# Layer two's query stage and feed-forward moved, tile by tile, beside the gathered rows of an earlier tile

## Chip, cores, metric

One NeuronCore of a Trainium2 chip runs the whole program. The metric is the device time of one execution in microseconds (us). The engines are named as in the profile: PE is TensorE (PEld its weight loads), DVE is VectorE, ACT is ScalarE, POOL is GpSimd and SP is SyncE, which only issues DMAs here.

## What is computed

Three parts follow one another on 1250 nodes with 512 channels: a two-layer relational graph network and a two-layer attention network that both read the normalised input, and a layer that gathers 64 rows for each node from a table of 65536 rows. Cut to what matters here (one layer of the attention network, and the gathering layer):

```python
# attention network, layer i (HEADS 8, DIM_HEAD 64, 256 random features, MULT 4)
y = layernorm(x, ln1_g[i], ln1_b[i])
q, k, v = y @ Wq[i] + bq[i], y @ Wk[i] + bk[i], y @ Wv[i] + bv[i]      # by heads
qp = ratio * (exp(q_dash - q_diag - max(q_dash)) + eps)                  # query features
kp = ratio * (exp(k_dash - k_diag - max(k_dash)) + eps)                  # key features
ctx = einsum('bhnm,bhnd->bhmd', kp, v)
o = einsum('bhmd,bhnm,bhn->bhnd', ctx, qp, 1.0 / einsum('bhnm,bhm->bhn', qp, kp.sum(axis=2)))
x = x + o @ Wo[i] + bo[i]
x = x + gelu(layernorm(x, ln2_g[i], ln2_b[i]) @ W1[i] + b1[i]) @ W2[i] + b2[i]

# gathering layer, on xn = layernorm(x0 + graph + attention)
q = (xn @ Wq + bq).reshape(-1, 8, 128)
s1t, i1 = top_k(q[..., :64] . keys[:, 0], 8)     # of 256
s2t, i2 = top_k(q[..., 64:] . keys[:, 1], 8)
scores, best = top_k((s1t[:, None] + s2t[None]).reshape(64), 8)
indices = take(i1 * 256 + i2, best)              # 8 heads x 8 = 64 rows a node
vals = relu(einsum('bd,bhkd->bhk', xn, w_down[indices])) * softmax(scores)
out = x + einsum('bhk,bhkd->bd', vals, w_up[indices])
```

## The kernel before, in words

The nodes lie in ten tiles of 125 rows; `h` in SBUF holds the residual stream of all ten. All is float32. Each engine runs a program of its own, in the order in which it is written, and waits on semaphores by hand; a wait holds up all that stands behind it on that engine. DMAs go out from SP, from ACT and, for the indirect ones, from POOL.

The program's last part, from about 1270 us on, is layer two of the attention network and the gathering layer:

- `attn1_*` (queries, keys, values of all tiles), `attn2_*` (key features and the context), and then `attn3_*`, the query stage: 40 units, four for each tile and two heads for each unit. For a unit PE makes the features (L801), DVE their maximum (L716, L718), ACT the exponentials (L750), PE turns them (L819), DVE copies them out (L728), PE multiplies them with the context (L830); once a tile, the result is normalised (L701, L703), turned (L785), multiplied with `Wo` (L793) and added to `h` (L708, L710), with the statistics of the next layer norm (L736, L740).
- `mem_*` does all the rest. The feed-forward runs on pairs of tiles, 250 columns at a time, cut into "halves" (half a pair's hidden units; `half`, `pieces`): L1306 is the first matrix, L1316 the second, L1413 the Gelu on ACT. Before any row is gathered, PE runs halves 0 and 1, six pieces of half 2, the query projection and the key scores of tile 0 (`front`: L1252, L1260, L1274), and then the rest of half 2; DVE does `finish` (residual, layer norm) of the first pair and the search `top` (L1497 to L1563) of tile 0; `behind` (L1339, L1344) spreads its indices over 128 partitions.
- Then comes the loop over ten tiles and, in each, 64 slots. One slot is 32 nodes times four rows: POOL issues an indirect DMA (L1229) that gathers 128 rows of 4 KB (`w_down` and `w_up` side by side) into one of 12 places of a ring; DVE multiplies and sums the first half of each row (`dot`, L1613), ACT spreads the weight on a 128x32 diagonal (`diag`, L1449), PE adds the second half of the rows to its accumulator (`row`, L1326) in column group `s % 4` of the array, 32 columns each. When PE is through with a row, its place is free for the gather twelve slots on. Two rows are done at a time (`late`), one slot behind.
- Beside the slots of tile t each engine takes steps of other work at fixed slot numbers: `front`, `top` and `behind` of tile t+1 (`TURN_AT`, `QUERY_AT`, `SCORE_AT`, `SEARCH_AT`, `SPREAD_AT`), and half t+3 of the feed-forward (`HALF_AT`), so tiles 0 to 6 have a half beside them and tiles 7 to 9 none.

Further up, layer one of the graph network reads `xn` back from DRAM tile by tile (`gx`, loaded by SP at L983, turned on PE at L1025).

Of the kernel before, what the change touches and what calls it, by code (L numbers as in the profile page):

```python
# [12 lines left out]

# [7 lines left out]
U32 = mybir.dt.uint32  # L21
# [6 lines left out]
P = 125  # L28
# [16 lines left out]
SLOTS = PKH * TOPK  # L45
RING = 12
# [4 lines left out]
def build(nc, a, out):  # L51
    with ExitStack() as ctx:
# [14 lines left out]
        res_d = dram("res_d", [NODES, DIM])  # L67
        adj_zero, adj_b_zero = (x[0:CELLS, :].rearrange("(z p f w) o -> z p f (w o)", z=5, p=P, f=4) for x in (adj, adj_b))
# [8 lines left out]
        h = sb("h", [P, TILES, DIM])  # L77
# [22 lines left out]
        def view(region, at, shape, parts=128):  # L100
# [6 lines left out]
            if len(shape) == 3:  # L107
# [7 lines left out]
        c_bqf = cols[:, 48:56]  # L115
        b_v, b_o = (biasb[:, i, :] for i in range(2))
# [46 lines left out]
        wsel = view(stage, 2024, [DRING, WIDE])  # L163
        selx = view(stage, 2280, [4, 128], P)
        mask = stage[:, 2792:2792 + WIDE]
        xrep = view(wflat, 6144, [4, DIM])
        res_p = view(stage, 3024, [2, DIM], P)
# [4 lines left out]
        mvm = small[:, 0:4].rearrange("p (j s) -> p j s", j=2)  # L172
# [41 lines left out]
        s_att = sem("att_loaded")  # L214

# [17 lines left out]
        def rsqrt(dve, s, n, src, c0, w, row=0):  # L233
# [8 lines left out]
            for _ in range(4):  # L242
# [9 lines left out]
            return n  # L252
        RSQ = 18
# [21 lines left out]
        CONSTS = 9 + 2  # L275
# [421 lines left out]
        def attn3_dve(dve, l):  # L697
# [14 lines left out]
            for n in range(UNITS + 10):  # L712
# [16 lines left out]
                if n >= 4 and n % 2 == 0 and (n - 4) // 4 < TILES:  # L729
                    normalize((n - 4) // 4, (n - 4) % 4 // 2)  # L730
# [1005 lines left out]
```

## Time and profile before

| | us |
|---|---|
| median of 3 runs | 2681.03 (2672.0 to 2681.23) |
| the profiled execution, its own time | 2680.9 |
| its span, first to last instruction | 2679.1 |
| PE busy / DVE / ACT / POOL in the span | 2393.2 / 1459.6 / 678.2 / 1048.9 |
| mean granted TensorE clock | 0.947 of full speed |

A busy share of the whole span says little, since the parts have different limits; the rows further down are read by stretch. PE's durations overlap, because matrix products are pipelined: what one costs is the distance to the start of the next. A float32 product is two instructions in the trace.

### The profile page before, as it was taken

What the parts mean: (1) busy time and instruction counts of PE and PEld (TensorE: products, weight loads), DVE (VectorE), ACT (ScalarE), POOL (GpSimd) and SP (SyncE); (2) the same over time, 40 slices, a digit from 0 to 9 for tenths busy, and PEclk for the clock granted to TensorE, in tenths of its full rate; (3) what the DMA queues carried; (4) which work ended last, traced back from release to release, by engine and by line L of the source; (5) the groups of instructions that cost most, each with busy time, mean ns of one, the idle gap of its engine ahead of it and who ended that gap; (6) DMA issues with size and microseconds to landing.
All of it is one profiled execution on the core that took longest, in us unless ns stands there. A gap on an engine that the chain in (4) does not pass through costs nothing.

```text
span 2679.1 us, 27581 instructions
## 1 busy us (share of the span) xinstructions
PE 2393.2 (89%) x9500; PEld 1232.9 (46%) x9500; DVE 1459.6 (54%) x3793; ACT 678.2 (25%) x1687; POOL 1048.9 (39%) x885
## 2 busy tenths in 40 slices
PE   3999989999799999999999999798998998896765
PEld 2666656666344444444665656443333333332210
DVE  3764665644666500001234651467767787687775
ACT  1346231121110001000336322123323333332322
POOL 0047877771111100000000000076766766776775
PEclk9999989999899999999999999899999999998866
DMA  9944234549566630332000500099999998999998
GB/s 302 277 104 118 15 80 110 127 111 215 181 185 184 166 76 0 107 102 86 5 1 3 175 1 8 10 361 341 377 347 349 374 374 326 369 374 351 394 405 340
DMA packets 235969, 524.42 MB, mean 196 GB/s; under 512 B 99362, under 2 KB 99737, under 8 KB 231675
## 3 DMA queue, kind: packets, MB, share of 16 engines
q0 software_dynamic: 170032, 379.99, 41.8%
q1 hardware_dynamic: 57477, 137.07, 16.8%
q10 hardware_dynamic: 8330, 5.71, 0.7%
q8 instruction: 71, 1.16, 0.2%
q14 instruction: 59, 0.48, 0.1%
HBM read 489.51 MB, written 45.34 MB: 200 GB/s over the span
## 4 chain that ended last, share of the span: by engine, by line
PE 70%; DVE 14%; DMA 8%; POOL 4%; issue 3%; ACT 1%; SPq 0%; POOLq 0%; DVEq 0%; ACTq 0%
PE bank L1071 13%; PE bank L1326 6%; PE bank L1048 5%; PE bank L1306 5%; PE bank L906 4%; PE bank L917 4%; PE bank L1316 4%; PE bank L679 3%; PE bank L793 3%; PE bank L571 3%; PE bank L585 3%; PE bank L1058 3%; PE bank L578 3%; DMA qv<-in_L_ffn_rows,qv 2%; PE bank L611 2%
## 5 line engine op out<-in xcount | busy, mean ns | idle before, releaser
L1229 POOL DMA_INDIRECT qv<-in_L_ffn_rows,qv x269 | 276.2, 1027 | 929.4 <-DVE qv L1563 820.7
L1449 ACT ACTIVATE stage<-stage,qv 128x32 f32<-128x32 f32 x640 | 197.8, 320 | 467.3 <-DVE qv L1613 201.7
L285 POOL DMA_INDIRECT adj<-e_cnt,e_idx x80 | 168.1, 2101 | 211.2 <-issue 181.3
L1326 PE MATMUL bank<-qv,stage 128*32 128x512 f32 x538 | 189.8, 684 | 59.9 <-ACT stage L1449 41.6
L1613 DVE SCALAR_TENSOR_TENSOR qv<-qv,wreg 128x512 f32<-128x512 f32 x269 | 197.3, 745 | 55.7 <-DMA qv<-in_L_ffn_rows,qv 54.0
L1229 POOL DMA_INDIRECT ring_more<-in_L_ffn_rows,qv x159 | 165.8, 1043 | 59.8 <-issue 40.6
L285 POOL DMA_INDIRECT adj_b<-e_cnt,e_idx x80 | 166.6, 2082 | 50.8 <-issue 25.2
L1306 PE MATMUL bank<-stage,big 128*128 128x250 f32 x640 | 175.4, 401 | 7.5 <-ACT stage L1408 7.5
L1071 PE MATMUL bank<-big,wreg 125*125 125x512 f32 x400 | 172.0, 592 | 0.0
L1071 PE MATMUL bank<-big,qv 125*125 125x512 f32 x400 | 171.8, 592 | 0.0
L1316 PE MATMUL bank<-big 128*125 128x512 f32 x320 | 170.2, 625 | 0.0
L1306 PEld LDWEIGHTS bank<-stage,big 128*128 128x128 f32 x640 | 115.9, 194 | 109.2 <-issue 92.2
L879 DVE SCALAR_TENSOR_TENSOR qv<-wreg,att_b,qv 128x2048 f32<-128x2048 f32 x60 | 138.4, 2347 | 24.8 <-DMA wreg<-in_L_gnn_basis 22.0
L1326 PE MATMUL bank<-big,stage 128*32 128x512 f32 x212 | 129.0, 695 | 25.4 <-ACT stage L1449 15.3
L1132 DVE TENSOR_TENSOR big<-bank,big 125x512 f32<-125x512 f32 x20 | 13.8, 692 | 246.9 <-PE bank L1071 246.9
L1048 PE MATMUL bank<-qv,stage 128*125 128x512 f32 x320 | 146.9, 603 | 0.0
L1326 PE MATMUL bank<-ring_more,stage 128*32 128x512 f32 x318 | 126.9, 688 | 15.4 <-ACT stage L1449 15.1
L906 PE MATMUL bank<-stage,big 128*128 128x250 f32 x640 | 138.9, 377 | 1.2 <-ACT stage L938 1.2
L917 PE MATMUL bank<-big 128*125 128x512 f32 x320 | 139.0, 592 | 0.0
L1613 DVE SCALAR_TENSOR_TENSOR ring_more<-ring_more,qv,wreg 128x512 f32<-128x512 f32 x159 | 116.7, 744 | 29.3 <-DMA ring_more<-in_L_ffn_rows,qv 28.3
L906 PEld LDWEIGHTS bank<-stage,big 128*128 128x128 f32 x640 | 122.5, 192 | 20.1 <-issue 6.0
L1229 POOL DMA_INDIRECT big<-in_L_ffn_rows,qv x106 | 109.8, 1036 | 52.0 <-issue 26.2
(232 smaller groups left out, 4012.0 us busy)
## 6 DMA issues: line engine op xcount, KB each, us to landing
wreg<-in_L_gnn_basis SPq DMA_DIRECT2D x30, 1024.0 KB, 5.6
stage<-in_L_gnn_basis POOLq DMA_DIRECT2D x45, 512.0 KB, 4.5
big<-in_L_mix_W SPq DMA_DIRECT2D x4, 4096.0 KB
adj<-adj_b POOLq DMA_DIRECT2D x9, 1328.1 KB, 22.9
adj<-wreg SPq DMA_DIRECT2D x5, 2187.5 KB
adj_b<-wreg SPq DMA_DIRECT2D x5, 2187.5 KB
wreg<-adj SPq DMA_DIRECT2D x10, 1093.8 KB
qv<-adj SPq DMA_DIRECT2D x10, 1093.8 KB
```

What stands on the lines that cost most here:

```text
L285: nc.gpsimd.indirect_dma_start(out=(adj, adj_b)[g % 2], out_offset=bass.IndirectOffsetOnAxis(ap=e_idx[:, g:g + 1], axis=0), in_=e_cnt[:, g ...
L879: nc.vector.scalar_tensor_tensor(wrel[:, 0, r, :], wreg[:, n % BRING, :], att_b[:, 0, ds(i * BLOCKS + (r * BASES + n), 1)], wrel[:, 0, r, ...
L906: mm = nc.tensor.matmul(psum[F1_BANKS[n % 4]][:, 0:PT], w1_sb[:, k, 128 * n:128 * n + 128], y_t[:, k, :], start=(k == 0), stop=(k == KC - 1))
L917: mm = nc.tensor.matmul(psum[5 + j][0:P, :], act_t[:, k % HH, P * j:P * j + P], w2_sb[:, k, :], start=(k == 0), stop=(k == HC - 1))
L1048: mm = nc.tensor.matmul(psum[2 + 3 * j + r][0:P, :], gx_t[:, j, P * k:P * k + P], wrel[:, gl, r, 512 * k:512 * k + 512], start=(k == 0), s ...
L1071: mm = nc.tensor.matmul(psum[AGG_BANKS[j]][0:P, :], slabs[gl][:, j, c, :], zrel[:, c, :], start=(c == 0), stop=(c == COLT - 1))
L1229: nc.gpsimd.indirect_dma_start(out=ring[place(t, s)], out_offset=None, in_=a["L0_ffn_rows"], in_offset=bass.IndirectOffsetOnAxis(ap=slots_ ...
L1306: mm = nc.tensor.matmul(psum[F_BANKS[n % 2]][:, 0:PT], w1_sb[:, k, 128 * n:128 * n + 128], y_t[:, k, :], start=(k == 0), stop=(k == KC - 1))
L1316: mm = nc.tensor.matmul(psum[5 + j][0:P, :], act_t[:, k % HH, P * j:P * j + P], w2_sb[:, k, :], start=(k == 0), stop=(k == HC - 1))
L1326: nc.tensor.matmul(psum[7][WIDE * g:WIDE * g + WIDE, :], wsel[:, s % DRING, :], ring[place(t, s)][:, DIM:ROW], start=(s < 4), stop=(s >= S ...
L1449: nc.scalar.activation(wsel[:, s % DRING, :], mask, ACT.Relu, scale=inner[:, s:s + 1]).then_inc(p_diag, 1)
L1613: nc.vector.scalar_tensor_tensor(ring[place(t, s)][:, 0:DIM], ring[place(t, s)][:, 0:DIM], probs_of[t % 2][:, s:s + 1], xrep[:, s % 4, :], ...
```

## The change

1. The query stage of layer two runs ahead of the loop for tiles 0 and 1 alone (`PRE = 2`). That of tile T = 2 to 9 becomes steps `attend(T)` beside the slots of tile T-2, on one PSUM bank at a time; the copy of the turned features moves from DVE to ACT. The queries of these tiles are stored to DRAM (`q_d`) and come back one tile at a time.
2. The feed-forward runs a tile at a time (`mlp`, 125 columns) in place of halves of pairs: tiles 0 and 1 ahead of the loop, tile T = 2 to 9 behind its `attend` beside tile T-2. So tiles 0 to 7 have both beside them, tiles 8 and 9 none. Layer norms are taken by tile.
3. `late` waits for four rows and issues them together, one in each column group.
4. `h` keeps four tiles in SBUF; tiles 4 to 9 are stored to `h_d` in the graph network's first layer and loaded back one by one; the room takes three of the 12 places of the ring.
5. Start-up: the keys are turned behind the feed-forward of tile 0; three steps of the feed-forward of tile 1 stand between two heads' scores. The reciprocal root takes three Newton steps in place of four, throughout.

The core of the diff:

```diff
+PRE = 2
+HBUFS = 4
+ACTS = 4
...
+        h_d = dram("h_d", [NODES, DIM])
+        q_d = dram("q_d", [TILES, 128, KC * P])
...
-        ring = [region[0:128, at + ROW * n:at + ROW * n + ROW] for region, at, count in ((qv, 5056, 5), (ctx_flat, 0, 1), (stage, 4048, 1), (big, 18384, 2), (ring_more, 0, 3))
-                for n in range(count)]
+        ring = [region[0:128, at + ROW * n:at + ROW * n + ROW] for region, at, count in ((qv, 6528, 3), (big, 17408, 3), (ring_more, 0, 3))
+                for n in range(count)] + [hflat[:, HBUFS * DIM + ROW * n:HBUFS * DIM + ROW * n + ROW] for n in range(3)]
...
+        def q_stores_sp(sp):
+            sp.wait_ge(m["sq"], 2 * ADDS["sq"] + 4)
+            for T in range(PRE, TILES):
+                sp.dma_start(q_d[T].rearrange("p (c n) -> p c n", c=KC), q_t[:, :, P * T:P * T + P]).then_inc(s_q, 16)
...
+            if gl == 0:
+                sp.dma_start(tok(h_d)[:, HBUFS:TILES, :], h[:, HBUFS:TILES, :]).then_inc(s_h, 16)
...
-        HALF_AT = [11 + (k * 43) // PIECES for k in range(PIECES)]
...
+        MLP_AT = 28
+        LATE_PE = [0, 3, 3, 5, 6, 6, 8, 9, 9, 11, 12, 14, 17, 19, 20, 27] + [MLP_AT + n for n in range(2 * HC)]
+        LATE_DVE = [2, 5, 8, 10, 11, 16, 22, 22, 23, 24, 25, 25, 26, 26] + [61, 61, 62, 62, 63, 63, 63, 63, 63]
+        LATE_ACT = [2, 4, 5, 7, 8, 10, 11, 13, 18, 28] + [0] * HC
...
+                features(0)
+                yield
+                features(1)
+                yield
+                turn(0)
+                yield
+                product(0)
...
+                        for k in range(KC):
+                            mm = nc.tensor.matmul(psum[F_BANKS[n % 2]][:, 0:P], w1_sb[:, k, 128 * n:128 * n + 128], y1_t[:, k, :],
                                                   start=(k == 0), stop=(k == KC - 1))
...
-                if n >= 0 and n % 2:
+                if n >= 0 and n % 4 == 3:
                     pe.wait_ge(p_diag, n + 1)
-                    row((n - 1) // SLOTS, (n - 1) % SLOTS)
-                    row(n // SLOTS, n % SLOTS)
+                    for s in range(4):
+                        row(n // SLOTS, n % SLOTS - 3 + s)
...
-            for _ in half(0):
+            for _ in mlp(0):
                 pass
...
+            keys_turn()
+            second = mlp(1)
+            for _ in range(8):
+                next(second)
+            ahead = front(0)
+            for _ in range(1 + PKH):
+                next(ahead)
+            for _ in range(PKH):
+                next(ahead)
+                for _ in range(3):
+                    next(second, None)
```

How the order on the engines moves, at three places. In each list a name ahead of `<-` is what is written and the names behind it what is read; `x4` is so many in a row; line numbers are each kernel's own.

On PE, from the end of tile 0's feed-forward up to the first key scores, before (L1316 second matrix, L1292 turn, L1306 first matrix, L1252 and L1260 query, L1274 scores):

```order
L1316 MATMUL bank<-big 125x512 x6
L1292 MATMUL bank<-ident,stage 128x125 x8
L1306 MATMUL bank<-stage,big 128x250 x10
L1252 MATMUL bank<-ident,qv 128x125 x4
L1260 MATMUL bank<-qv,wreg 128x125 x32
L1274 MATMUL bank<-wreg,qv 125x256 x16
L1306 MATMUL bank<-stage,big 128x250 x2
L1316 MATMUL bank<-big 125x512
```

and now (L1429 second matrix, L1295 keys, L1410 turn, L1421 first matrix, L1305 and L1313 query, L1327 scores):

```order
L1429 MATMUL bank<-big,stage 125x512 x3
L1295 MATMUL bank<-ident,qv 128x128 x16
L1410 MATMUL bank<-ident,stage 128x125 x4
L1421 MATMUL bank<-stage,big 128x125 x12
...
L1305 MATMUL bank<-ident,qv 128x125 x4
L1313 MATMUL bank<-qv,wreg 128x125 x32
L1327 MATMUL bank<-wreg,qv 125x256 x2
L1429 MATMUL bank<-big,stage 125x512
L1421 MATMUL bank<-stage,big 128x125 x4
L1429 MATMUL bank<-big,stage 125x512
L1327 MATMUL bank<-wreg,qv 125x256 x2
```

The keys now stand behind the first feed-forward, and the scores of two heads have three feed-forward steps between them where the eight heads followed one another.

On PE in the loop, the first slots of tile 0, before (L1326 `row`):

```order
L1326 MATMUL bank<-qv,stage 32x512 x2
L1252 MATMUL bank<-ident,qv 128x125 x4
L1260 MATMUL bank<-qv,wreg 128x125 x4
L1326 MATMUL bank<-qv,stage 32x512 x2
L1260 MATMUL bank<-qv,wreg 128x125 x16
L1326 MATMUL bank<-qv,stage 32x512
L1326 MATMUL bank<-ctx_flat,stage 32x512
L1260 MATMUL bank<-qv,wreg 128x125 x12
```

and now (L1438 `row`; L1340 features, L1349 turn, L1361 product of the query stage):

```order
L1340 MATMUL bank<-projbd,qv 125x512
L1349 MATMUL bank<-ident,big 128x125 x4
L1313 MATMUL bank<-qv,wreg 128x125 x4
L1438 MATMUL bank<-qv,stage 32x512 x3
L1438 MATMUL bank<-big,stage 32x512
L1313 MATMUL bank<-qv,wreg 128x125 x8
L1361 MATMUL bank<-ctx_flat,stage 125x65 x4
L1313 MATMUL bank<-qv,wreg 128x125 x8
L1340 MATMUL bank<-projbd,qv 125x512
L1349 MATMUL bank<-ident,big 128x125 x4
L1313 MATMUL bank<-qv,wreg 128x125 x12
```

Four rows stand together, and between two such groups lie the whole query projection and two steps of the query stage.

On DVE in the loop, slots 2 to 11 of tile 0 now (L1788 `dot`, L1711 and L1713 the maximum of a unit, L1719 and L1721 normalising, L1627 search):

```order
L1788 SCALAR_TENSOR_TENSOR qv<-qv 128x512
L1711 TENSOR_REDUCE small<-bank 125x2
L1713 SCALAR_TENSOR_TENSOR small<-small 125x2
L1788 SCALAR_TENSOR_TENSOR big,qv<-big,qv 128x512 x3
L1711 TENSOR_REDUCE small<-bank 125x2
L1713 SCALAR_TENSOR_TENSOR small<-small 125x2
L1788 SCALAR_TENSOR_TENSOR ring_more,qv<-ring_more,qv 128x512 x3
...
L1719 RECIPROCAL small<-bank 125x4
L1721 TENSOR_TENSOR stage<-bank,small 125x256
L1788 SCALAR_TENSOR_TENSOR h,qv<-h,qv 128x512
L1627 MAX qv<-bank 125x8 x2
```

Before, only `dot` and the search stood there; the steps between them, each behind a wait for PE, are new on DVE in this place.

## Rows read from the trace of the kernel before

**Rows 1.** Stages: length, busy us (count) PE, PEld, DVE, ACT, POOL; clock; DMA share, GB/s.

```profile
1467.00:1607.00 140.00, 130.50 (x702) 85.62 (x701) 87.85 (x202) 39.97 (x93) 0.00 (x0) 0.99 0.25 85
1607.00:1739.00 132.00, 108.26 (x485) 72.71 (x484) 38.51 (x154) 22.81 (x48) 0.01 (x1) 0.90 0.02 8
1743.00:2415.00 672.00, 606.90 (x2796) 242.08 (x2796) 503.72 (x1663) 214.06 (x628) 472.87 (x455) 0.95 0.97 360
2415.00:2679.00 264.00, 174.16 (x728) 43.71 (x728) 186.06 (x574) 70.44 (x220) 183.13 (x183) 0.75 0.95 372
```

**Rows 2.** The same for tiles 2, 3 and 8 of the loop.

```profile
1932.00:2034.00 102.00, 90.22 (x402) 34.35 (x400) 75.43 (x249) 31.30 (x91) 73.12 (x70) 0.93 0.99 367
2034.00:2124.00 90.00, 83.36 (x400) 33.79 (x400) 67.29 (x224) 30.12 (x91) 63.55 (x59) 0.98 0.95 348
2502.00:2587.00 85.00, 59.37 (x300) 18.22 (x300) 68.66 (x221) 24.64 (x78) 65.03 (x66) 0.82 1.02 400
```

**Rows 3.** Who waited for whom, 1743 to 2415 us: total, times, longest.

```profile
DVE qv L1497 <- PE bank L1274: 95.1, 46, 10.1
POOL qv L1229 <- PE bank L1326: 33.0, 26, 3.0
```

**Rows 4.** The chain that ended last, inside the query stage: start, length, link.

```profile
1514.42 3.49 PE bank L793 x8
1527.72 3.49 PE bank L793 x8
```

**Rows 5.** Timeline of the start-up: start, length, engine, line, idle before.

```profile
1672.03 0.69 DVE L1582 TENSOR_TENSOR h<-bank,h 125x512 f32<-125x512 f32 x1 [55.94 <-PE bank L1316]
1683.63 7.41 PE L1260 MATMUL bank<-qv,wreg 128*128 128x125 f32 x64 [0.68 <-ACT qv L1426]
1690.97 0.70 PE L1274 MATMUL bank<-wreg,qv 64*125 64x256 f32 x4
1714.64 0.23 DVE L1506 CAST qv<-qv 125x128 f32<-125x128 uint32 x1
1723.48 0.22 DVE L1549 SCALAR_TENSOR_TENSOR qv<-qv 125x64 f32<-125x64 f32 x1
1737.39 0.75 PE L1344 MATMUL bank<-qv,stage 125*32 125x16 f32 x64
1738.98 1.04 POOL L1229 DMA_INDIRECT qv<-in_L_ffn_rows,qv  x1 [820.73 <-DVE qv L1563]
```

**Rows 6.** Timeline of PE in the loop, tile 2.

```profile
2000.21 1.02 PE L1316 MATMUL bank<-big 128*125 128x512 f32 x2
2001.16 1.05 PE L1326 MATMUL bank<-ring_more,stage 128*32 128x512 f32 x4
2002.15 1.11 PE L1306 MATMUL bank<-stage,big 128*128 128x250 f32 x4
2003.19 1.05 PE L1326 MATMUL bank<-qv,stage 128*32 128x512 f32 x4
```

**Rows 7.** Timeline of PE in layer two's keys: four column groups at once (L591).

```profile
1386.39 1.05 PE L591 MATMUL bank<-stage,headsel 128*32 128x250 f32 x16
1387.37 1.98 PE L611 MATMUL bank<-projbd,stage 128*125 128x512 f32 x4
```

**Rows 8.** DVE by line, query stage (1487 to 1580 us): busy us, mean ns.

```profile
L728 DVE TENSOR_SCALAR stage<-bank 128x500 f32<-128x500 f32 x28 | 18.8, 672 | 0.0
```

**Rows 9.** Timeline: one of DVE's steps in a reciprocal root.

```profile
1608.01 0.17 DVE L244 TENSOR_TENSOR rs<-rs 125x10 f32<-125x10 f32 x1
```

**Rows 10.** The page: `dot` by line (busy, mean ns).

```profile
L1613 DVE SCALAR_TENSOR_TENSOR qv<-qv,wreg 128x512 f32<-128x512 f32 x269 | 197.3, 745 | 55.7 <-DMA qv<-in_L_ffn_rows,qv 54.0
```

**Rows 11.** DMA issues of the loop: median us to landing.

```profile
ring_more<-in_L_ffn_rows,qv POOLq DMA_INDIRECT x159, 6.6
```

**Rows 12.** Timeline around the graph network's first `gx` tiles.

```profile
689.26 31.63 SPq L983 DMA_DIRECT2D stage<-xn_d  x4
708.41 0.59 PE L1025 MATMUL bank<-ident,stage 125*128 125x125 f32 x4
```

More of the change, by code:

```diff
@@ L14 @@
+import itertools
 from contextlib import ExitStack
@@ L1388, in mem_pe @@
                         next(ahead, None)
-                    for _ in range(HALF_AT.count(s)):
-                        next(beside, None)
+                    for _ in range(LATE_PE.count(s)):
+                        next(later, None)
                     late(t * SLOTS + s - LAG)
@@ L1393, in mem_pe @@
                     pass
-                for _ in beside:
+                for _ in later:
                     pass
@@ L1415, in half @@
-            def half(g):
-                i, low = g // 2, HH * (g % 2)
-                for what in pieces(g):
-                    if what[0] == "turn" and g % 2 == 0:
-                        scale(i)
-                    if what[0] == "f1b":
-                        gelu(i, low + what[1])
+                yield
+                for n in range(HC):
+                    act.wait_ge(f_f1_pe, HC * T + n + 1)
+                    nc.scalar.activation(a1_t[:, n % ACTS, :], psum[F_BANKS[n % 2]][:, 0:P], ACT.Gelu, bias=c_h1[:, n:n + 1]).then_inc(f_f1, 1)
@@ L1460, in mem_act @@
             biased(0, 1)
-            for _ in third:
+            for _ in second:
                 pass
@@ L1467, in mem_act @@
             for t in range(TILES):
-                beside = half(half_of(t)) if half_of(t) else iter(())
+                later = itertools.chain(attend(t + PRE), mlp(t + PRE)) if t + PRE < TILES else iter(())
                 spread_x(t, 2)
@@ L1483, in mem_act @@
                             exps(t + 1)
-                    for _ in range(HALF_AT.count(s)):
-                        next(beside, None)
-                for _ in beside:
+                    for _ in range(LATE_ACT.count(s)):
+                        next(later, None)
+                for _ in later:
                     pass
@@ L1634, in mem_dve @@
                 pass
+            for _ in finish(1):
+                pass
             for t in range(TILES):
                 ahead = top(dve, t + 1) if t + 1 < TILES else iter(())
-                after = finish(t // 2 + 1) if t % 2 == 0 and t + 2 < TILES else iter(())
+                later = itertools.chain(attend(t + PRE), finish(t + PRE)) if t + PRE < TILES else iter(())
                 for s in range(SLOTS):
@@ L1650, in mem_dve @@
                         next(ahead, None)
[L1651 to L1652 removed]
+                    for _ in range(LATE_DVE.count(s)):
+                        next(later, None)
                 for _ in ahead:
                     pass
[L1655 removed]
+                for _ in later:
                     pass
```

461 lines of the change are left out of this document (293 added, 168 removed).

## The prediction

> **What bounds the kernel now.** I read the stages first, then the loop by tile, then waits and timelines. The reader is to see two regimes. Up to 1739 us PE is busy (130.5 of 140 us in the query stage, 108 of 132 in the start-up) and the DMA engines are nearly idle, shares 0.25 and 0.02 [rows 1]. In the loop the DMA engines are full: share 0.97 over tiles 0 to 6, 0.95 over the last three and the end [rows 1]. With the feed-forward beside it a tile takes 672 / 7 = 96.0 us; without it tile 8 takes 85, at share 1.02, which is the floor that the transfers set: 1.33 us for each of 64 gathers [rows 2]. So the first seven tiles run 11 us above the floor. There PE is busy (90.22 + 83.36) / 2 = 86.8 us a tile and DVE (75.43 + 67.29) / 2 = 71.4 [rows 2]; DVE waits for PE's scores and POOL for PE's rows to free a place [rows 3]. PE is what ends last.
>
> **What the change removes ahead of the loop.**
> - Query stage: a tile follows the next at 1527.72 - 1514.42 = 13.30 us [rows 4]; eight leave: -106.4.
> - First feed-forward: DVE waits 55.9 for a pair [rows 5]. A tile alone: the first matrix is 128 instructions of 125 columns, which in the query projection (same shape) take 7.41 / 64 = 0.116 [rows 5], so 14.8; the second is 16 products at 0.95 [rows 6], 15.2; with 1.5 to fill, 31.5: -24.4.
> - From there to the first score: 1690.97 - 1672.03 = 18.9 [rows 5]. Now PE has the keys and their copies (some 4, an estimate), tile 1's turn and scaling (3), five pieces at 0.93 and two at 0.95 (6.5), then turn and query projection (8.7): 22.2, with `finish` beside it: +3.3.
> - Scores: 23.7 for eight heads [rows 5]. A score (0.6) and three pieces (2.8) make at least 3.5 a head: 28, +4.3.
> - From the search's end to the first gather: 24.3, though the indices stand ready at 1723.7; PE comes to spread them at 1737.4, behind the rest of half 2 [rows 5]. That rest is done between the scores now: 9.1 + 1.6 = 10.7: -13.6.
> - Newton: four steps of 0.17 less [rows 9]: -0.7.
>
> Sum -137: the first gather goes out near 1602 in place of 1739.
>
> **What it adds to a tile of the loop** (0 to 7).
> - PE. Rows in fours: 32 pairs at 0.99 [rows 6] become 16 groups. The nearest row is L591, four column groups at once: 16 instructions, two rounds, in 0.98 [rows 7], where 16 of that width one by one take 4 x 1.04 [rows 6]. A round at 512 columns then costs what one product costs, 0.95, and I take 1.0: -15.7. Packing has a price in the Trainium skill, "TensorE: Matmul & The Clock Gate", Part 3: three column tiles measured 2.38 times as fast, not 3. By that share of the ideal a group would cost about 1.2 (an estimate) and a tile 3 us more; L591's row shows none of that loss.
> - First matrix: 16 groups at 1.04 [rows 6] become 128 x 0.116 = 14.8: -1.8. The second stays. Query stage: 130.5 / 10 [rows 1] less the context's turn: +12.8. PE: 86.8 - 15.7 - 1.8 + 12.8 = 82.
> - DVE. The stage's 87.85 / 10 [rows 1] less the copy that goes to ACT (18.8 / 7 = 2.7 [rows 8]): 6.1; 28 small steps of roots in place of nine: 19 x 0.17 = 3.2. DVE: 71.4 + 9.3 = 81. ACT (31.3 in a tile [rows 2]) gains some 9 with two table loads and stays far off.
> - Transfers: queries and residual, 500 KB a tile on 64 x 512: +1.5%, floor 86. A rule speaks against them: the Trainium skill, "DMA: Bandwidth & Descriptors", section "Why a DMA increments its semaphore by 16 and not by 1", gives a transfer the largest number of engines up to 16 that divides its slowest dimension, which is five for 125 rows. By it the residual's 250 KB would add 2.4% on five engines and some 2 us a tile for six tiles; no row here tells engines apart.
>
> So PE, DVE and the transfers all want 81 to 86, and what counts is where in the tile. At the floor's pace four slots are 5.3. Slots 0 to 7 on PE: spreads 1.9, two rounds of rows 2, three features 2.9, two turns 1, a product 1, the query's turn 0.5, seven heads of the projection 6.5: 15.8 where 10.6 would do, and before it was about 12.9. Slots 8 to 27 on DVE: 20 dots at 0.75 [rows 10], five heads of search (8, an estimate from what 71.4 leaves), 7.5 of the query stage and its norm: 30.5 for 26.6. Slots 28 to 59 on PE: 32 pieces 30, rows 8, scores and spreads 5: 43 for 42.5. Slots 60 to 63: `finish` of one tile, 5, with four dots: 8. That is 97; steps lie two or three slots apart on the engines that hand over, which hides most of the rest: **99** a tile. Bounds: 86 (floor) and 96.0 + 13.3 = 109 (nothing of the stage hidden).
>
> **What is costed at nothing.** `h_d` (1500 KB) is stored ahead of the third `gx` load: issued at 689.3, wanted at 708.4 [rows 12]; at the gathers' 512 KB per 1.33 us it takes 4 us, on five of 16 engines 12, and 19 cover it; without cover up to 8. The query stores run while DMAs are idle. W1, W2, keys and Wq take 0.25 x 140 = 35 us from 1467 on [rows 1]; the feed-forward now wants W1 and W2 some 42 us after that. SP's wait for `finish` and for `take` lie behind each other, but each load has a tile's time.
>
> **Sum.** 2679.1 - 137 + (8 x 99 + 264 - 87) - (672 + 264) = 2575; with 1.8 around the span (2680.9 against 2679.1; the median is 2681.03) **2577 us**, 0.961 of before. A microsecond on x moves it by 8; x = 112 is where nothing is won.
>
> **Rivals.**
> 1. The relief on PE decides: with 16 us of rows gone, PE has slack, and tiles fall to the floor, 86 to 94, at 88 **2489**. For: 11 us a tile stand above the floor before, with PE the last. Against: DVE rises to 81 and PE falls by 5 only.
> 2. The query stage lies bare: PE, ACT and DVE hand each unit over four times in one bank, and a wait of any holds its dots or rows. At 109: **2657**. For: in its own stage nothing else ran and a unit took 3.3 us; DVE's waits for scores (95 us in seven tiles [rows 3]) show how late PE is already. The change not doing what it says belongs here: if four groups ran as two pairs, PE would have 98 a tile and x about 107, 2641.
> 3. The other side: the ring starves. A place is freed when its group of four is through. Four gathers (5.3), landing 6.6 [rows 11], four dots 3, weights 0.6, rows 1.0 and the wait L of a ready group for PE make one round of three groups: 16 x (16.5 + L) / 3 = 88 + 5.3 L a tile. L = 2 gives 99; from L = 4.5, x = 112, the gain is used up; at L = 6, 120, **2745**. For: seven heads of projection stand between two groups. Against: elsewhere PE has 4 us of other work between groups, of which a group meets a part.
>
> **Chances.** Forecast (x 94 to 104) 0.56; rival 1 0.19; rival 2 (104 to 111) 0.16; rival 3 at or above 111 0.07; something late upstream 0.02. The range takes in half of rivals 1 and 2: x 91 to 107.5, **2515 to 2645**. Three runs before spread over 0.35%, so 0.5% is about what can be told from no change: faster 0.91, same 0.04, slower 0.05.
>
> **What would show it.** The first gather near 1602; eight tiles of about 99 and two of 85 to 88; four rows on PE in about 1.0; DVE near 81 and PE near 82 busy in a tile; DVE waiting for the query stage's products in slots 2 to 16; POOL waiting for L1438. Wrong if the first gather is later than 1620, if groups of four take 2 us, if PE's granted clock falls in the middle slots where it now has gaps (0.82 in tile 8 [rows 2]) and pieces double, or if DMA share stays near 1 with tiles longer than 96.

## The result: 46 us faster, and why not 104

The changed kernel takes **2634.04 us** (median of 8 runs, 2627.26 to 2638.88) against 2680.14 for the kernel before beside it: a ratio of 0.9827, 95% interval 0.9811 to 0.9843. The profiled execution took 2630.42 us and spans 2628.6. The forecast was 2577: the sign and the start-up came out, and 57 us of the gain are missing, 53 in the profiled execution, which the rows below are read from. Nearly all of it lies in the eight tiles of the loop that carry the query stage and the feed-forward.

The start-up first. These rows of the timeline of the changed kernel answer to [rows 5] (start, length, engine, line; in brackets the idle time before):

```profile
1532.22 0.69 DVE L1757 TENSOR_TENSOR h<-bank,h 125x512 f32<-125x512 f32 x1 [30.82 <-PE bank L1429]
1548.29 7.41 PE L1313 MATMUL bank<-qv,wreg 128*128 128x125 f32 x64 [0.68 <-ACT qv L1553]
1555.63 0.70 PE L1327 MATMUL bank<-wreg,qv 64*125 64x256 f32 x4
1586.41 0.20 DVE L1660 CAST qv<-qv 125x64 f32<-125x64 uint32 x1
1591.45 1.16 PE L1456 MATMUL bank<-qv,stage 125*32 125x16 f32 x64 [7.33 <-DVE qv L1679]
1593.23 1.04 POOL L1282 DMA_INDIRECT qv<-in_L_ffn_rows,qv  x1 [677.97 <-DVE qv L1693]
```

The first gather goes out at 1593.2, 145.8 us earlier than before, where 137 were forecast. Piece by piece: the first feed-forward keeps DVE waiting 30.8 (31.5 forecast); from there to the first score 23.4 (22.2); the scores 30.8 (28); from the search's end to the gather 6.8 (10.7, counted from the cast that [rows 5] count from). Some 8 us more were won before that, in the query stage and ahead of it.

Now the loop. First the dots that open tiles 0 and 8 on DVE:

```profile
1598.70 0.75 DVE L1788 SCALAR_TENSOR_TENSOR qv<-qv 128x512 f32<-128x512 f32 x1
2448.88 0.75 DVE L1788 SCALAR_TENSOR_TENSOR ring_more<-ring_more,qv 128x512 f32<-128x512 f32 x1
```

850.2 us for eight tiles, 106.3 each and 105.8 from tile 2 on; the forecast was 99, before it was 96.0 [rows 2]. The rest of the span is 179.7 (177 forecast). So of the 53 us, 58 are 8 x 7.3 in the loop, 3 lie behind it, and the start-up gave back 8.

The stages of the changed kernel, to be held against [rows 1] and [rows 2] (length; busy us and count of PE, PEld, DVE, ACT, POOL; granted clock; DMA share, GB/s): the loop's eight tiles, five steady tiles (2 to 6), and tile 8.

```profile
1599.00:2449.00 850.00, 686.68 (x4256) 384.87 (x4254) 641.92 (x2168) 333.21 (x920) 517.50 (x516) 0.89 0.90 327
1814.00:2343.00 529.00, 428.62 (x2660) 240.08 (x2660) 401.56 (x1355) 208.90 (x575) 320.62 (x321) 0.89 0.90 328
2449.00:2537.00 88.00, 49.59 (x296) 18.05 (x300) 68.03 (x222) 25.43 (x78) 60.87 (x62) 0.65 0.96 367
```

A steady tile has 428.62 / 5 = 85.7 us of busy PE and 80.3 of busy DVE; 82 and 81 were forecast. The work is what it should be. What grew is the time in which PE does nothing: 105.8 - 85.7 = 20.1 us a tile, where before it was 96.0 - 86.7 = 9.3 [rows 1]. And the granted clock fell from 0.95 [rows 1] to 0.89. DMA share fell from 0.97 [rows 1] to 0.90.

What DVE waited for shows where the pace comes from. In tiles 2 to 6 of the kernel before (total us, times, longest; the largest row of each kind):

```profile
DVE qv L1497 <- PE bank L1274: 60.6, 30, 10.1
DVE qv L1613 <- DMA qv<-in_L_ffn_rows,qv: 20.5, 21, 3.2
```

and in the same five tiles now:

```profile
DVE qv L1627 <- PE bank L1327: 54.5, 25, 5.3
DVE big L1788 <- DMA big<-in_L_ffn_rows,qv: 7.0, 10, 1.2
```

All such rows together are, a tile, 12.6 us for PE and 10.6 for gathers that had not landed before, and 19.3 and 4.5 now. So before the change PE was not alone in ending last, though the prediction read it so; now the waits for PE are four times those for landings.

Whom PE waited for in those five tiles (total us, times, longest):

```profile
PE bank L1305 <- DVE qv L1780: 16.8, 5, 3.4
PE bank L1327 <- DVE qv L1632: 15.4, 10, 2.6
PE bank L1340 <- ACT big L1523: 14.8, 5, 3.1
PE bank L1421 <- ACT stage L1543: 13.2, 5, 2.6
PE bank L1410 <- DVE stage L1703: 10.3, 5, 2.1
PE bank L1438 <- ACT stage L1576: 8.3, 10, 0.9
PE bank L1456 <- DVE qv L1679: 8.2, 5, 1.7
PE bank L1349 <- ACT big L1523: 6.5, 5, 1.3
```

Each is a step that is handed over: the next tile's turned input (L1305) wants the normalization that DVE does behind the last steps of that tile; the second unit's features (L1340) want the first unit's exponentials off ACT; the feed-forward's turn (L1410) wants the norm, its first piece (L1421) ACT's scaling. PE takes its instructions in order, so rows, scores and pieces behind such a step wait too. The start of the feed-forward in tile 3 on PE's timeline, with one row of DVE's, and then the stretch in which the granted clock is low there (0.50 is the clock):

```profile
1964.39 1.22 PE L1327 MATMUL bank<-wreg,qv 64*125 64x256 f32 x4 [2.56 <-DVE qv L1632]
1967.66 1.09 PE L1410 MATMUL bank<-ident,stage 125*128 125x125 f32 x4 [2.05 <-DVE stage L1703]
1971.40 2.07 PE L1421 MATMUL bank<-stage,big 128*128 128x125 f32 x8 [2.65 <-ACT stage L1543]
1973.39 1.08 PE L1438 MATMUL bank<-qv,stage 128*32 128x512 f32 x3
1975.26 1.78 PE L1421 MATMUL bank<-stage,big 128*128 128x125 f32 x8
1976.97 0.70 PE L1327 MATMUL bank<-wreg,qv 64*125 64x256 f32 x4
1977.72 0.77 DVE L1627 MAX8 qv<-bank 125x8 f32<-125x256 f32 x2 [5.30 <-PE bank L1327]
1979.45 1.05 PE L1421 MATMUL bank<-stage,big 128*128 128x125 f32 x8
```

```profile
1962.94:1976.60 13.66, 7.51 (x30) 4.55 (x31) 9.06 (x37) 4.73 (x12) 6.13 (x7) 0.50 0.78 310
```

The piece that takes 1.05 at 1979.45 takes 2.07 right behind the waits: PE runs at 1.2 GHz there. Its clock fell at 1962.94, inside the first of three waits in a row (2.56, 2.05, 2.65), and rose at 1976.60, when PE had worked from 1971.40 on. The score at 1976.97 kept DVE waiting for 5.3 us, and its next dots stood behind that. Waits of PE can so cost twice, once while they last and once in what follows them. Summed over all PE rows of a steady tile against the granted clock's stretches, 14.8 of the 85.7 us lie at 1.2 GHz (before: 7.5 of 86.7), of which half, 7.4 (3.7), is the price. Without it PE's work fell from 83.0 to 78.3, within 0.1 of the forecast's -15.7 - 1.8 + 12.8 = -4.7. By the Trainium skill, "TensorE: Matmul & The Clock Gate", section "HAM oscillation — how this bites in real kernels", the price would be half of all throttled time, here 2 x 0.11 x 105.8 / 2 = 11.6 (an estimate); the rows give 7.4, since for more than a third of that time PE stands anyway.

The rows in fours do what was forecast. A group at the full clock, and what follows it:

```profile
1929.51 0.63 PE L1438 MATMUL bank<-qv,stage 128*32 128x512 f32 x3
1929.53 0.62 PE L1438 MATMUL bank<-big,stage 128*32 128x512 f32 x1
1929.96 0.60 PE L1438 MATMUL bank<-qv,stage 128*32 128x512 f32 x3
1929.98 0.59 PE L1438 MATMUL bank<-big,stage 128*32 128x512 f32 x1
1930.50 0.71 PE L1313 MATMUL bank<-qv,wreg 128*128 128x125 f32 x4
```

From 1929.51 to 1930.50: 0.99 for four rows (1.0 was taken). The loss by packing that the Trainium skill states in "TensorE: Matmul & The Clock Gate", Part 3, would have made it 1.2 (an estimate); the measurement decides.

### The profile page after: what moved, and what is told of

Read it like the earlier page. It is cut to its first block, busy times and chain, and to the rows that moved or that the text cites. A ratio compares the mean times of both kernels' runs of the same rounds, so it can differ in the third digit from the quotient of the medians.

```text
span 2628.6 us, 29245 instructions
## 1 busy us (share of the span) xinstructions
PE 2253.4 (86%) x10140; PEld 1273.0 (48%) x10140; DVE 1458.7 (55%) x3903; ACT 741.8 (28%) x1837; POOL 1033.4 (39%) x886
## 4 chain that ended last, share of the span: by engine, by line
PE 70%; DVE 19%; DMA 5%; issue 2%; ACT 2%; POOL 1%; SPq 0%; DVEq 0%; ACTq 0%
PE bank L1107 13%; PE bank L1084 5%; PE bank L940 4%; PE bank L951 4%; PE bank L1421 4%; PE bank L1438 4%; PE bank L1429 4%; PE bank L1313 3%; PE bank L708 3%; PE bank L600 3%; PE bank L614 3%; PE bank L1094 3%; PE bank L607 3%; PE bank L640 2%; PE bank L827 2%
## 5 line engine op out<-in xcount | busy, mean ns | idle before, releaser
L1282 POOL DMA_INDIRECT qv<-in_L_ffn_rows,qv x162 | 161.8, 999 | 784.6 <-DVE qv L1693 678.0
L1421 PEld LDWEIGHTS bank<-stage,big 128*128 128x128 f32 x1280 | 178.4, 208 | 100.3 <-issue 71.6
L1421 PE MATMUL bank<-stage,big 128*128 128x125 f32 x1280 | 189.6, 296 | 24.4 <-ACT stage L1543 24.4
L1282 POOL DMA_INDIRECT big<-in_L_ffn_rows,qv x160 | 159.8, 999 | 116.4 <-PE bank L1438 79.2
L1282 POOL DMA_INDIRECT h<-in_L_ffn_rows,qv x159 | 160.4, 1009 | 48.5 <-issue 44.2
L1429 PE MATMUL bank<-big,stage 128*125 128x512 f32 x320 | 165.6, 609 | 0.0
L1438 PE MATMUL bank<-big,stage 128*32 128x512 f32 x320 | 137.7, 725 | 28.5 <-ACT stage L1576 28.2
L1438 PE MATMUL bank<-ring_more,stage 128*32 128x512 f32 x318 | 134.6, 719 | 27.7 <-ACT stage L1576 27.4
L1168 DVE TENSOR_TENSOR big<-bank,big 125x512 f32<-125x512 f32 x20 | 13.8, 692 | 247.3 <-PE bank L1107 247.3
L940 PE MATMUL bank<-stage,big 128*128 128x250 f32 x640 | 139.5, 378 | 1.2 <-ACT stage L972 1.2
L951 PE MATMUL bank<-big 128*125 128x512 f32 x320 | 139.0, 592 | 0.0
L1788 DVE SCALAR_TENSOR_TENSOR qv<-qv 128x512 f32<-128x512 f32 x162 | 119.3, 743 | 24.5 <-DMA qv<-in_L_ffn_rows,qv 24.0
L940 PEld LDWEIGHTS bank<-stage,big 128*128 128x128 f32 x640 | 122.9, 192 | 20.3 <-issue 6.0
L1788 DVE SCALAR_TENSOR_TENSOR big<-big,qv 128x512 f32<-128x512 f32 x160 | 117.9, 744 | 23.6 <-DMA big<-in_L_ffn_rows,qv 23.4
```

The costliest lines, as they stand in the source:

```text
L940: mm = nc.tensor.matmul(psum[F1_BANKS[n % 4]][:, 0:PT], w1_sb[:, k, 128 * n:128 * n + 128], y_t[:, k, :], start=(k == 0), stop=(k == KC - 1))
L951: mm = nc.tensor.matmul(psum[5 + j][0:P, :], act_t[:, k % HH, P * j:P * j + P], w2_sb[:, k, :], start=(k == 0), stop=(k == HC - 1))
L1282: nc.gpsimd.indirect_dma_start(out=ring[place(t, s)], out_offset=None, in_=a["L0_ffn_rows"], in_offset=bass.IndirectOffsetOnAxis(ap=slots_ ...
L1421: mm = nc.tensor.matmul(psum[F_BANKS[n % 2]][:, 0:P], w1_sb[:, k, 128 * n:128 * n + 128], y1_t[:, k, :], start=(k == 0), stop=(k == KC - 1))
L1429: mm = nc.tensor.matmul(psum[5][0:P, :], a1_t[:, n % ACTS, :], w2_sb[:, n, :], start=(n == 0), stop=(n == HC - 1))
L1438: nc.tensor.matmul(psum[7][WIDE * g:WIDE * g + WIDE, :], wsel[:, s % DRING, :], ring[place(t, s)][:, DIM:ROW], start=(s < 4), stop=(s >= S ...
```

## The experiments

Two theories stood at first. A: the hand-overs between engines lie bare, and PE's waits in order are what a tile pays for. W: the engines' work in turn sets the pace, wherever it stands. B and H stand for the ring and for the transfers; C, from the fifth group on, for the clock behind a wait. All tiles below are means of steady tiles, from one first dot to another; PE's idle time is the tile less its busy time. The three rotated kernels also have the transfers split.

| kernel | us | ratio (95%) | tile | PE busy | PE idle | clock |
|---|---|---|---|---|---|---|
| before | 2680 | 1 | 96.0 | 86.7 | 9.3 | 0.95 |
| changed | 2634.0 | 0.9827 (0.9811 to 0.9843) | 105.8 | 85.7 | 20.1 | 0.89 |
| pairs | 2681.7 | 1.0025 (1.000 to 1.005) | 112.6 | 98.8 | 13.8 | 0.93 |
| no query stage | 2594.3 | one run | 99.8 | 75.4 | 24.4 | 0.81 |
| no feed-forward | 2569.3 | one run | 98.5 | 62.2 | 36.3 | 0.73 |
| later first piece | 2606.3 | 0.9736 (0.9705 to 0.9767) | 102.5 | 85.4 | 17.1 | 0.90 |
| split transfers | 2623.9 | 0.9796 (0.9777 to 0.9815) | 105.8 | 85.7 | 20.1 | 0.89 |
| both of these | 2600.8 | 0.9709 (0.9688 to 0.9731) | 102.3 | 85.2 | 17.1 | 0.90 |
| rotated | 2586.2 | 0.9655 (0.9635 to 0.9676) | 101.1 | 84.6 | 16.5 | 0.91 |
| short roots | 2636.5 | 0.9825 (0.9789 to 0.9861) | 105.8 | 87.5 | 18.3 | 0.87 |
| filled waits | 2603.1 | 0.9710 (0.9687 to 0.9733) | 101.7 | 91.6 | 10.1 | 0.95 |
| rotated, last steps apart | 2552.0 | 0.9529 (0.9500 to 0.9558) | 95.6 | 82.5 | 13.1 | 0.95 |
| the same, filled | 2542.1 | 0.9489 (0.9463 to 0.9514) | 95.6 | 85.2 | 10.4 | 0.98 |
| no query stage, split transfers | 2578.0 | 0.9614 (0.9574 to 0.9655) | 99.0 | 74.1 | 24.9 | 0.83 |

**Rows in pairs again.**

```diff
-                if n >= 0 and n % 4 == 3:
+                if n >= 0 and n % 2:
                     pe.wait_ge(p_diag, n + 1)
-                    for s in range(4):
-                        row(n // SLOTS, n % SLOTS - 3 + s)
+                    for s in range(2):
+                        row(n // SLOTS, n % SLOTS - 1 + s)
```

> Rows are added in pairs again (a pair as soon as both weights stand), all else as in the changed kernel, whose tile takes 105.8 us. Theory A (hand-overs of the query stage and the feed-forward between engines lie bare, PE's work still counts): PE gains 16 groups of about 1.0 a tile, +8 to +16: a tile of 114 to 122, 2700 to 2765 us in all. Rival B (places of the ring come free four at a time, and POOL, which waits 25 us a tile for rows, starves): a tile of 104 or less, at most 2620. Rival D (a group of four costs PE two pairs' time anyway): within 1 us of 105.8, about 2634.

Three steady tiles:

```profile
1937.00:2275.00 338.00, 296.32 (x1596) 147.93 (x1596) 239.23 (x815) 123.37 (x345) 193.79 (x193) 0.93 0.87 308
```

A tile of 112.6: PE is busy 13.1 us longer and idle 6.3 less. B falls: here DVE waits for no landing at all in five tiles, and yet the tile is longer. So does D. The increase of 6.8 lies below A's 8 to 16: of 13 us of PE's work half filled time in which PE stood. Without the rows in fours the change would have been worth nothing: what the start-up wins the loop takes back.

**Parts left out.** The query stage beside the loop, then the two matrices with their Gelu:

```diff
             def attend(T):
-                k4 = KC * (T - PRE)
...
+                for _ in range(15):
+                    yield
```

> Leaves out the query stage of tiles 2 to 9 beside the loop (features, exponentials, products, output projection and the loads of the queries); their normalization and feed-forward stay. Theory A: its hand-overs between slots 2 and 27 go with it, more than its 12.8 us of PE: a tile of 86 to 91, about 2634 - 8 x 17 = 2500. Rival W (a tile is the sum of PE's work and its idle time elsewhere): 105.8 - 12.8 = 93, 2530. Rival B (ring freed in fours): above 100, over 2585.

```diff
             def mlp(T):
+                if T >= PRE:
+                    for _ in range(1 + 2 * HC):
+                        yield
+                    return
                 pe.wait_ge(f_z, T + 1)
...
```

> Leaves out the feed-forward's two matrices and its Gelu for tiles 2 to 9 beside the loop; the query stage and all normalizations stay. Theory A: slots 28 to 63, 56.8 us now, fall to the transfers' pace of 1.33 a slot (48), slots 0 to 27 stay at 49: a tile of 95 to 98, about 2560. Rival W (PE's work decides, 30 us of it leave): the floor of 86 to 88, 2480 to 2490. Rival B: above 100, over 2585.

Five steady tiles of each, in this order:

```profile
1814.00:2313.00 499.00, 376.86 (x2320) 198.85 (x2320) 380.76 (x1292) 170.04 (x500) 323.13 (x321) 0.81 0.94 345
```

```profile
1797.00:2290.00 493.00, 311.01 (x1840) 134.63 (x1840) 400.03 (x1351) 154.10 (x455) 330.53 (x321) 0.73 0.96 352
```

Without the query stage, 13.9 us of PE's work less (at equal clock; 12.8 were forecast) bought 6.0, which neither A nor W allows. B's time fits (2594, over 2585) and its tile nearly (99.8, above 100): in this kernel, late landings stay a cause. Without the feed-forward, 30 us less bought 7.3: far from W, and just outside A's range (98.5 for 95 to 98), with slots 28 to 63 at 50.3 and slots 0 to 27 at 48.2, near what A had (48 and 49). PE's idle time rose to 24.4 and 36.3 and the clock fell to 0.81 and 0.73, so what was left of PE's work grew dearer. W is out in its plain form, and A in the form that a stage takes its waits along when it goes: other waits come up under them. Landings are one such wait: DVE waits 12.2 and 9.0 us a tile for them here, for 4.5 in the changed kernel.

**One hand-over covered.** The first piece three slots behind the turn instead of one:

```diff
-        LATE_PE = [..., 17, 19, 20, 27] + [MLP_AT + n for n in range(2 * HC)]
+        PIECE_AT = sorted([30 + n for n in range(30)] + [42, 46])
+        LATE_PE = [..., 17, 19, 20, 27] + PIECE_AT
-        LATE_ACT[10:] = [MLP_AT + n + 1 for n, what in ...]
+        LATE_ACT[10:] = [PIECE_AT[n] + 1 for n, what in ...]
```

> The first piece of the feed-forward on PE moves from one slot behind its turn to three slots behind it (slots 30 to 59, two slots with two pieces), so that ACT's scaling and its table load lie under rows. Theory A: the wait of PE for the scaling (2.65 us), the half clock behind it (some 2) and the late score behind both go: slots 28 to 35 lose 4 to 6 us, a tile of 100 to 102, 2590 to 2605. Rival W and rival B: 105 to 107, 2630 to 2645.

PE at the same place, one tile (lines stand one lower: L1411 is the turn, L1439 rows, L1422 the first matrix):

```profile
1852.83 1.09 PE L1411 MATMUL bank<-ident,stage 125*128 125x125 f32 x4 [2.57 <-DVE stage L1704]
1853.85 1.06 PE L1439 MATMUL bank<-ring_more,stage 128*32 128x512 f32 x1
1856.40 1.22 PE L1328 MATMUL bank<-wreg,qv 64*125 64x256 f32 x4 [0.61 <-DVE qv L1633]
1857.55 4.70 PE L1422 MATMUL bank<-stage,big 128*128 128x125 f32 x24
```

The 2.65 us of waiting before the first piece are gone, rows and a score lie there instead. 102.5 a tile, close to A's 100 to 102; 2606, a microsecond over its range and far from W's. The half clock did not go with the wait, as A had expected: the 24 instructions at 1857.55 take 4.70 and lie mostly at 1.2 GHz, and its price, summed as above, stays 7.4 us a tile. What the tile gained is PE's idle time, 3.0 us. So a wait costs by itself, whatever the clock does: a start two slots too early cost 3.3 us a tile, 28 us in all.

**Transfers of 125 rows in two pieces**, alone and with the later piece:

```diff
+        def moved(sp, to, got, done):
+            for r in ROWS:
+                sp.dma_start(to[r], got[r]).then_inc(done, 16)
-                    sp.dma_start(res_p, tok(res_d)[:, t + 2, :]).then_inc(p_res, 16)
+                    moved(sp, res_p, tok(res_d)[:, t + 2, :], p_res)
```

> The three transfers of 125 rows in each tile (residual in, output out, h in) are issued as 112 + 13 rows each, on the same queue; all else as in the changed kernel. In the run without the query stage the dots of slots 4 to 11 stood 1.95 us apart and waited for landings, while residual, output and h were moved. Rival H (these transfers crowd a few DMA engines and the gathers share them): slots 4 to 11 lose 4 us or more, a tile of 100 to 102, at most 2605 us. Theory A (in this kernel the engines' hand-overs fill slots 4 to 11, and the landings lie under them): a tile of 104 to 106, 2620 to 2640.

> The later first piece and the three transfers in 112 + 13 rows together. Theory A: as the later piece alone, 2598 to 2608 us, a tile of 102. Rival H: a tile of 97 to 99, 2565 to 2580.

The tile stays at 105.8 alone and at 102.3 with the later piece: here the landings lie under the hand-overs, as A had it. The 10 us by which the split kernel's median is lower show in the first tile (105.6 for 109.1) and the last (88.8 for 91.6). Whether landings could matter was asked where the query stage is gone:

> The kernel without the query stage beside the loop (2594 us, a tile of 99.5, 15.4 us for slots 4 to 11, where dots wait for landings), with residual, output and h moved in 112 + 13 rows. By the Trainium skill's rule on how many engines serve 125 rows (page DMA: Bandwidth & Descriptors, section Why a DMA increments its semaphore by 16 and not by 1) the dots of slots 4 to 11 then follow each other in about 1.4 us in place of 1.95. Rival H: that stretch falls to 11 or 12, a tile to 95 to 97, 2555 to 2575 us. If the landings are late for another cause (the ring freed in fours, PE's rows behind seven heads of projection): 15 to 16 for that stretch, a tile of 99 to 100, 2588 to 2600.

It took 2578.0 us, between the two. Slots 4 to 11 went from 15.4 to 14.0 and the tile from 99.8 to 99.0, so H named a small part of the lateness; what makes up the rest, the places that come free in fours among it, stays open for that kernel. The transfers themselves show the effect plainly. The queue's row (packets, MB, share of 16 engines) without the query stage, in the 13 us that output and h take as 125 rows, and in the 5 us that they take there as 112 + 13:

```profile
q1 hardware_dynamic: 258, 0.51, 10.9%
```

```profile
q1 hardware_dynamic: 304, 0.51, 29.2%
```

The same half megabyte, in 13 us at a tenth of the engines' time or in 5 at three tenths. That agrees with the rule of the Trainium skill, "DMA: Bandwidth & Descriptors", section "Why a DMA increments its semaphore by 16 and not by 1", by which 125 rows go to five engines and 112 to sixteen.

**DVE's small steps cut.** A Newton step in two instructions:

```diff
+                nc.vector.scalar_tensor_tensor(t, y, y, v, ALU.mult, ALU.mult).then_inc(s, 1)
+                dve.wait_ge(s, n + 1)
+                nc.vector.scalar_tensor_tensor(y, t, 1.5, y, ALU.subtract, ALU.mult).then_inc(s, 1)
```

> The two reciprocal roots of a tile take 8 small DVE steps in place of 14 (a Newton step in two instructions), about 1.0 us each; all else as in the changed kernel. Theory A (DVE is what ends last in slots 60 to 63 and 24 to 27): both microseconds show, a tile of 103.5 to 105, 2616 to 2628 us. Rival W' (DVE has 25 us of idle time in a tile, and PE decides): no change, 2630 to 2638.

Five steady tiles, and the groups of rows in slot 52 (here L1453), which in the changed kernel ran at 0.63 and 0.61:

```profile
1819.00:2348.00 529.00, 437.58 (x2660) 243.56 (x2660) 393.88 (x1296) 209.67 (x575) 322.64 (x320) 0.87 0.91 328
```

```profile
2012.39 1.07 PE L1453 MATMUL bank<-qv,stage 128*32 128x512 f32 x3
2013.25 1.07 PE L1453 MATMUL bank<-qv,stage 128*32 128x512 f32 x3
```

No change, as W' had it, but not for its reason. PE's waits did become shorter, by 1.8 us a tile (20.1 to 18.3). PE's busy time rose by the same 1.8 (85.7 to 87.5) and the clock fell to 0.87: a stretch of rows that ran at 2.4 GHz now runs at 1.2. In this profile the clock took what the roots gave. This made theory C.

**Waits filled with work that nobody reads.**

```diff
+            def idle(bank, at, count):
+                for _ in range(count):
+                    nc.tensor.matmul(psum[bank][:, at:at + 256], ident[:, :], projbd[:, 0:256], start=True, stop=True)
             def front(t):
+                if t >= PRE:
+                    idle(0, 0, 6)
                 pe.wait_ge(p_x, t + 1)
...
```

> 19 matmuls of 256 columns that nobody reads (about 0.5 us each at the full clock, 9.5 us of useless work a tile) are put on PE ahead of four of its longest waits: 6 ahead of the turn of the next tile's input (it waits 3.4 us), 5 ahead of the second unit's features (3.0), 4 ahead of the feed-forward's turn (2.1) and 4 ahead of its first piece (2.65); all else as in the changed kernel. Theory C (a wait costs twice: PE stands, and what it does behind the wait runs at the granted clock of 0.5, 7.4 us a tile by now against 3.7 before the change): the fillers lie in time that PE lost anyway, the clock rises from 0.89 to 0.95 or more, and a tile falls to 101 to 104, 2597 to 2620 us. Rival W (useless work is work): a tile of 107 to 115, 2645 us or more. If the fillers neither cost nor help (the work behind the waits isn't what ends last): 105.8, 2630 to 2640.

Five steady tiles, and the feed-forward's start (L1303 the fillers, L1421 the turn, L1434 the first matrix):

```profile
1805.00:2314.00 509.00, 457.81 (x2854) 270.01 (x2853) 402.61 (x1356) 210.47 (x575) 323.15 (x321) 0.95 0.94 341
```

```profile
2051.18 2.85 PE L1303 MATMUL bank<-projbd,ident 128*128 128x256 f32 x8
2053.83 1.09 PE L1421 MATMUL bank<-ident,stage 125*128 125x125 f32 x4
2054.71 2.33 PE L1303 MATMUL bank<-projbd,ident 128*128 128x256 f32 x8
2057.57 1.16 PE L1434 MATMUL bank<-stage,big 128*128 128x125 f32 x8 [0.53 <-ACT stage L1556]
```

Some 9 us of useless work a tile make the tile 4.1 us shorter and the kernel 31 us faster. The first piece takes 1.16 where it took 2.07, the clock is 0.95 as it was before the change. C came out as forecast here. The price of the half clock fell from 7.4 to 4.6 us a tile. With the clock back where it had been, 4.1 of the 7.3 us that a tile missed in the loop are back, and the others stay.

**The query stage and feed-forward eight slots earlier**, so that the first units lie in the tile before and DVE has slots between its last steps and the next tile's input; in the second kernel the last steps one to a slot (the lists below are its own); in the third with fillers too. All three have the transfers in 112 + 13 rows.

```diff
-        LATE_PE = [0, 3, 3, 5, 6, 6, 8, 9, 9, 11, 12, 14, 17, 19, 20, 27] + [MLP_AT + n for n in range(2 * HC)]
-        LATE_DVE = [2, 5, 8, ...] + [61, 61, 62, 62, 63, 63, 63, 63, 63]
...
+        ROT = 8
+        PIECE_AT = [22 + n for n in range(2 * HC)]
+        LATE_PE = [n - ROT for n in (0, 3, 3, 5, 6, 6, 8, 9, 9, 11, 12, 14, 17, 19, 20)] + [19] + PIECE_AT
+        LATE_DVE = [n - ROT for n in (2, 5, 8, ...)]
+        FINISH_AT = [55, 56, 57, 58, 59, 60, 61, 62]
...
```

> The query stage, feed-forward and norm of a tile start eight slots earlier on all three engines (the first two units of the query stage in the last eight slots of the tile before, or ahead of the loop; the feed-forward's pieces in slots 22 to 53, one a slot, three behind their turn; its last steps on DVE in slots 55 to 57), with the transfers in 112 + 13 rows. Theory A (what costs is that PE waits in order at the tile's boundary, where DVE still finishes the tile that PE wants, and between the query stage's units): the boundary's wait of 3.4 and the units' waits lie under rows, a tile of 92 to 97, 2535 to 2570 us with some 5 us ahead of the loop. Rival W (PE's and DVE's work in turn sets the pace, wherever it stands): a tile of 101 to 104, 2600 to 2625.

> The rotated kernel (2586 us, a tile of 101), with the last eight steps of a tile on DVE one in each of slots 55 to 62, in a row of their own, so that the next tile's first maxima don't queue behind them. Theory A (PE's second unit waits up to 7.5 us for the first exponentials, which wait for DVE's eight steps in three slots): a tile of 96 to 99, 2550 to 2575 us. If something else ends last there (PE's rows, transfers): 100 to 101, 2580 to 2590.

> The same with 11 fillers of 256 columns ahead of three of the waits (4, 4 and 3). Theory C: 2 to 4 us a tile below the rotated kernel with its last steps apart, 15 to 30 us less in all. Rival W: 2 to 5 us a tile above it.

Five steady tiles of the second:

```profile
1795.00:2273.00 478.00, 412.48 (x2662) 227.38 (x2661) 397.17 (x1358) 212.41 (x576) 318.13 (x321) 0.95 0.98 363
```

The first came out in W's range by the tile (101.1) and between A and W by the time (2586 us): DVE's eight steps in three slots kept the next tile's first maxima, and through ACT PE's second unit, waiting, as the second kernel shows, which differs from it in the slots of these eight steps alone. Set apart, a tile takes **95.6**, a little less than A's 96 to 99, with the same instructions of work on every engine. Against the changed kernel PE's idle time is 7.0 us less and the price of the half clock 3.8 for 7.4; the clock is at 0.95, DMA share at 0.98. W is out for good. The split transfers changed no steady tile under the old order; what they give under the new one was not run by itself (DVE waited 4.5 us a tile for landings in the changed kernel, 2.5 with the split alone, 0.8 here). The fillers added nothing per tile (95.6 again), where C expected 2 to 4 less and W 2 to 5 more: both missed. Their own work (5.0 at equal clock) took up what PE's idle time (2.7) and the half clock (2.2) gave back. Of the 10 us between the two medians, the profiled executions show 3.8 ahead of the loop and 2.9 behind its eight tiles; the intervals touch. Both kernels are faster than the changed one; the last, at 0.9489, is the fastest that was run.

## Why the prediction was wrong, step by step

- **Start-up.** Right: 145.8 us against 137; no piece behind the query stage is off by more than 4, and 8 more were won in that stage and ahead of it. The store of `h_d` and of the queries cost nothing that shows: the products of layer two's context start at 1427.48 in the chain of the changed kernel (L708) and at 1430.05 in that of before (L679).
- **PE's work.** Right in sum at equal clock, -4.7 us a tile; a group of four in 0.99; taking them away costs 13.1 of busy time (15.7 had been forecast as their gain; at equal clock it is 15.1). That the sum is right to the tenth is luck: the query stage's work is 13.9 by the run without it (12.8 forecast), which leaves -3.4 for the rest, where -1.8 stood.
- **DVE's work.** Right: 80.3 against 81.
- **From work to tile: the step that failed.** The forecast took for each stretch of slots the engine with the most work and added 2 us for hand-overs, as "steps lie two or three slots apart on the engines that hand over, which hides most of the rest". From the starts of the dots (means of tiles 2 to 6; in the last column the steps of the query stage and the feed-forward stand eight slots earlier) the stretches came out as:

| slots | before | forecast | changed | later first piece | filled waits | rotated, apart |
|---|---|---|---|---|---|---|
| 0 to 7 | 11.5 | 15.8 | 12.0 | 12.3 | 12.2 | 11.7 |
| 8 to 27 | 34.3 | 30.5 | 37.1 | 36.8 | 34.9 | 33.4 |
| 28 to 59 | 43.1 | 43 | 46.6 | 43.7 | 44.5 | 44.9 |
| 60 to 63 | 7.6 | 8 | 10.2 | 9.7 | 10.1 | 5.5 |

The hand-overs were put at 2 in sum; the stretches came out at 105.9 against 97.3 of work, 8.6 more, though the first was taken 3.8 too long. The miss is largest in slots 8 to 27: the kernel before already took 34.3 there, more than the 30.5 that were forecast with the query stage added, since the sum of an engine's work holds none of its waits. In PE's time, it stood 20.1 us a tile, where the 99 left room for 99 - 82 = 17, and 3.7 us of half clock came on top of the 3.7 that the busy time of before already held: 3.1 + 3.7 = 6.8 us a tile. The prediction named the clock among the things that would make it wrong, but priced it at nothing. That is how the time divides; that the waits cause it is shown by the runs that move steps and leave the work, above all by the eight last steps of DVE, 5.5 us a tile by their slots alone.
- **Rivals.** The second (query stage bare, 104 to 111 a tile, 2657) is the nearest, and 105.8 lies in its range. Its mechanism, a wait of any engine holds its dots or rows, is what the waits show; but it lies as much at the feed-forward's start and the tile's boundary as in the query stage, and its second half (four rows run as two pairs) is false. The first (floor) is out at DMA share 0.90. The third (ring starves in fours) is out as what decides: DVE waits 4.5 us a tile for landings, 10.6 before the change, and in pairs, where it waits for none, the tile is longer.
- **Signs to look for.** DVE waited for the query stage's features, and POOL for L1438, as forecast; here in the loop's eight tiles, with the row that answers to the first of [rows 3]:

```profile
DVE qv L1627 <- PE bank L1327: 86.5, 39, 5.6
POOL big L1282 <- PE bank L1438: 76.5, 32, 5.9
DVE small L1711 <- PE bank L1340: 38.7, 15, 5.6
```

What stays open: what each single hand-over costs can't be added up from single runs, as each removed wait changes the clock behind others; the later piece gave 3.3, the fillers 4.1, the new order with the split transfers 10.2. Why the clock fell with the short roots and stayed low with the later piece is not shown. That a wholly different order would go below 95.6 was not tried.

## What to carry to other kernels

When work is threaded into a loop of in-order engines, the busy time of the busiest engine is a floor that no kernel here reached: list every hand-over, count the slots between giver and taker at the pace of the loop, and price each one that has fewer than its latency, the table load and DVE's queue of steps included. Price what TensorE does behind a wait at the granted clock that the rows behind such waits show. Then move slots before cutting work: here one slot list was worth 28 us and another, together with the split transfers (10 by themselves), 82, while 2 us of DVE's work a tile were worth nothing and 30 of PE's only 7 a tile.

## What the runs showed of the hardware

- Useless matmuls ahead of a wait can pay: 19 of 256 columns a tile took the granted clock from 0.89 to 0.95 and 31 us off the kernel; where PE was idle for only 13 us a tile and the clock already at 0.95, 11 of them no longer changed the tile.
- Less work can lower the clock: without the feed-forward PE's granted clock was 0.73 in the same loop.
- Half a megabyte in two transfers of 125 rows took 13 us beside the gathers, in 112 + 13 rows 5.
